# Expert blocks numbered in the order in which they open, rows gathered image by image beside later blocks, finished rows stored from ScalarE's queue

### Which function is being tuned?

```python
logits = xf @ wg + bg                            # xf: 16384 x 128, 8 experts
top_vals, top_idx = jax.lax.top_k(logits, 2)
gate_w = jax.nn.softmax(top_vals, axis=-1)
onehot = jax.nn.one_hot(top_idx, 8)
combine = jnp.einsum('tke,tk->te', onehot, gate_w)
h = jax.nn.relu(jnp.einsum('td,edf->etf', xf, w1) + b1[:, None, :])   # 128 -> 256
y = jnp.einsum('etf,efd->etd', h, w2) + b2[:, None, :]                # 256 -> 128
out = jnp.einsum('etd,te->td', y, combine)
t = t + out
```

### What was edited?

Blocks are numbered in the order in which an image opens them: after each image VectorE keeps, per expert, how many rows and blocks there are so far, and places rows by block number, so that a block's rows lie at a fixed place in xs_dram and only its expert is looked up in a table. All 71 blocks of xs_dram are filled during the attention. As image k can have rows in the first 4k+11 blocks only, its rows are complete once those are stored. A finished block is stored as one piece, in block order, by a DMA that ScalarE issues; SyncE loads rows when their buffer has been gated. GpSimd issues no scatters in the block stage, but gathers each image's two rows per token, 16 indirect DMAs per image, once its blocks are stored and one of three buffers is free. TensorE adds the two rows of a token and turns them in one accumulation, half an image at a time in one bank (which the turned rows of every second block had before); VectorE adds the residual. This is done for 11 images between blocks (after blocks 18, 23, ... 68) and for 5 behind the last block.

```diff
+BLOCKS_FOR = [min(BLOCKS, ((k + 1) * TOK * TOP + EXPERTS * (SLOTS - 1)) // SLOTS) for k in range(IMAGES)]
...
-        xs_dram = dram("xs_dram", (XS_ROWS, ROW))
-        y_dram = dram("y_dram", (Y_ROWS, P))
+        xs_dram = dram("xs_dram", (BLOCKS * SLOTS, ROW))
+        y_dram = dram("y_dram", (BLOCKS * SLOTS, P))
...
+        def y_stores(blocks, n):
+
+            return 16 * ((blocks + YR_BUFS - 1 - n) // YR_BUFS)
+
+
+        SUM_FROM, SUM_EVERY = 18, 5
+        sum_at = {SUM_FROM + SUM_EVERY * k: k for k in range(IMAGES) if SUM_FROM + SUM_EVERY * k < BLOCKS - 1}
+        SUMS_LATE = range(len(sum_at), IMAGES)
...
                                  bias_tab[:, :, :]).then_inc(w_saved, 16)
+                if 0 <= it < len(FILLED_TO):
+                    filled = FILLED_TO[it - 1] if it else 0
+                    if it:
+                        sp.wait_ge(fill_done, filled * 16)
+                    for b in range(filled, FILLED_TO[it]):
+                        sp.dma_start(xs_dram[b * SLOTS:(b + 1) * SLOTS, :].rearrange("(p j) c -> p (j c)", j=SUB),
+                                     a["fill"].rearrange("(p j) c -> p (j c)", j=SUB)).then_inc(fill_done, 16)
...

-            sp.wait_ge(table_done, 1)
-            for e in range(EXPERTS):
-                end = sp.value_load(ends_i[0:1, e:e + 1], min_val=0, max_val=XS_ROWS - SLOTS)
-                sp.dma_start(xs_dram[bass.ds(end, SLOTS), :].rearrange("(p j) c -> p (j c)", j=SUB),
-                             a["fill"][e].rearrange("(p j) c -> p (j c)", j=SUB)).then_inc(fill_done, 16)
-            sp.wait_ge(fill_done, (EXPERTS + 1) * 16)
             for k in range(TOP):
                 sp.wait_ge(sent[k], IMAGES * SENT_INC)
-            sp.wait_ge(score_ready, 2 * IMAGES * STEPS)
             sp.wait_ge(value_done, IMAGES * UNITS)
             sp.wait_ge(w_saved, 32)
+
             def load_rows(b):
-                row = sp.value_load(table_i[0:1, 1, b:b + 1], min_val=0, max_val=XS_ROWS - SLOTS)
                 if b >= XS_BUFS:
-                    sp.wait_ge(y_sent[(b - XS_BUFS) % YR_BUFS], ((b - XS_BUFS) // YR_BUFS + 1) * SUB * 16)
-                sp.dma_start(xs[b % XS_BUFS], xs_dram[bass.ds(row, SLOTS), :].rearrange("(p j) c -> p j c", j=SUB)
+                    sp.wait_ge(y_gated, b - XS_BUFS + 1)
+                sp.dma_start(xs[b % XS_BUFS], xs_dram[b * SLOTS:(b + 1) * SLOTS, :].rearrange("(p j) c -> p j c", j=SUB)
                              ).then_inc(xs_in[b % XS_BUFS], 16)

             def load_weights(b):
-                e = sp.value_load(table_i[0:1, 0, b:b + 1], min_val=0, max_val=EXPERTS - 1)
+                if b == 0:
+                    sp.wait_ge(table_done, 1)
+                e = sp.value_load(table_i[0:1, b:b + 1], min_val=0, max_val=EXPERTS - 1)
                 if b >= W_BUFS:
                     sp.wait_ge(y_done, b - W_BUFS + 1)
                 sp.dma_start(w_buf[b % W_BUFS].bitcast(F32),
@@ -567,18 +578,9 @@
                 if T2_FROM <= b < T2_FROM + T2_BUFS:
                     sp.wait_ge(t2_saved, IMAGES * 16)
                     sp.dma_start(t2_in[b - T2_FROM], t2_dram[b - T2_FROM]).then_inc(t2_in_done, 16)
-
-            for n in range(YR_BUFS):
-                sp.wait_ge(y_sent[n], ((BLOCKS - 1 - n) // YR_BUFS + 1) * SUB * 16)
-            for k in range(IMAGES):
-                if k >= C_BUFS:
-                    sp.wait_ge(summed, k - C_BUFS + 1)
-                sp.dma_start(y_pair[k % C_BUFS].rearrange("p t k c -> p t (k c)"),
-                             y_dram[k * TOK * TOP:(k + 1) * TOK * TOP, :]
-                             .rearrange("(t p k) c -> p t (k c)", p=P, k=TOP)).then_inc(pair_in[k % C_BUFS], 16)
-                if C_BUFS <= k < C_BUFS + IMAGES - T2_BUFS:
-                    sp.wait_ge(result_done, k - C_BUFS + 1)
-                    sp.dma_start(t2_in[k - C_BUFS], t2_dram[k - C_BUFS + T2_BUFS]).then_inc(t2_late, 16)
+            for k in range(T2_BUFS, IMAGES):
+                sp.wait_ge(result_done, HALVES * (k - T2_BUFS + 1))
+                sp.dma_start(t2_in[k - T2_BUFS], t2_dram[k]).then_inc(t2_late, 16)

         @block.gpsimd
         def _(pool):
...

-            for b in range(BLOCKS):
-                pool.wait_ge(y_gated, b + 1)
-                for j in range(SUB):
-                    pool.indirect_dma_start(y_dram[:, :],
-                                            bass.IndirectOffsetOnAxis(ap=xs[b % XS_BUFS][:, j, INDEX_COL:INDEX_COL + 1].bitcast(I32), axis=0),
-                                            y_row[b % YR_BUFS][:, j, :], None).then_inc(y_sent[b % YR_BUFS], 16)
             for k in range(IMAGES):
-                pool.wait_ge(pair_in[k % C_BUFS], (k // C_BUFS + 1) * 16)
-                if k >= 2:
-                    pool.wait_ge(sum_turned, k - 1)
-                pool.tensor_tensor(y_sum[k % 2].rearrange("p (t c) -> p t c", c=P), y_pair[k % C_BUFS][:, :, 0, :],
-                                   y_pair[k % C_BUFS][:, :, 1, :], ALU.add).then_inc(summed, 1)
+                for n in range(YR_BUFS):
+                    pool.wait_ge(y_sent[n], y_stores(BLOCKS_FOR[k], n))
+                if k >= C_BUFS:
+                    pool.wait_ge(sum_turned, HALVES * (k - C_BUFS + 1))
+                for t in range(TILES):
+                    for n in range(TOP):
+                        pool.indirect_dma_start(y_pair[k % C_BUFS][:, t, n, :], None, y_dram[0:BLOCKS_FOR[k] * SLOTS, :],
+                                                bass.IndirectOffsetOnAxis(ap=slot[:, k, n * TILES + t:n * TILES + t + 1],
+                                                                          axis=0)).then_inc(pair_in[k % C_BUFS], 16)

         @block.tensor
         def _(pe):
...

+            pe.wait_ge(pairs_done, 1)
+            pe.matmul(ps[0:1, SIDE_BANK, 0:BLOCKS], pair_expert[:, :], pair_mask[:, :], start=True,
+                      stop=True).then_inc(table_pe, 1)
+
             def turn_block(b):
                 pe.wait_ge(xs_in[b % XS_BUFS], (b // XS_BUFS + 1) * 16)
-                if b >= 2:
-                    pe.wait_ge(x_low_done, b - 1)
+                if b >= 1:
+                    pe.wait_ge(x_low_done, b)
                 for j in range(SUB):
-                    mm = pe.transpose(ps[:, T_BANK + b % 2, j * P:(j + 1) * P], xs[b % XS_BUFS][:, j, 0:P], ident[:, :])
+                    mm = pe.transpose(ps[:, T_BANK, j * P:(j + 1) * P], xs[b % XS_BUFS][:, j, 0:P], ident[:, :])
                 mm.then_inc(turned, 1)

             def three_passes(dst, w, high_at, low_at, high, low, start, stop):
@@ -1004,6 +1012,17 @@
                 for j in range(SUB):
                     mm = pe.transpose(ps[:, Y_BANK, j * P:(j + 1) * P], y_sb[b % 2][:, j * P:(j + 1) * P], ident[:, :])
                 mm.then_inc(y_turned, 1)
+
+            def add_rows(k):
+                pe.wait_ge(pair_in[k % C_BUFS], (k // C_BUFS + 1) * PAIR_INC)
+                for c in range(HALVES):
+                    if HALVES * k + c:
+                        pe.wait_ge(result_done, HALVES * k + c)
+                    for t in range(4):
+                        for n in range(TOP):
+                            mm = pe.matmul(ps[:, C_BANK, t * P:(t + 1) * P], y_pair[k % C_BUFS][:, 4 * c + t, n, :], ident[:, :],
+                                           start=(n == 0), stop=(n == TOP - 1))
+                    mm.then_inc(sum_turned, 1)

             turn_block(0)
             turn_block(1)
...
-            for k in range(IMAGES):
-                pe.wait_ge(summed, k + 1)
-                if k == 0:
-                    pe.wait_ge(h_done, BLOCKS * FT)
-                if k >= 2:
-                    pe.wait_ge(result_done, k - 1)
-                for t in range(TILES):
-                    mm = pe.transpose(ps[:, 2 * (k % 2) + t // 4, (t % 4) * P:(t % 4 + 1) * P],
-                                      y_sum[k % 2][:, t * P:(t + 1) * P], ident[:, :])
-                mm.then_inc(sum_turned, 1)
+                if b in sum_at:
+                    add_rows(sum_at[b])
+            for k in SUMS_LATE:
+                add_rows(k)

         @block.scalar
         def _(act):
...
@@ -1189,11 +1201,18 @@
             def gated(b):
                 act.wait_ge(y_turned, b + 1)
                 if b >= YR_BUFS:
-                    act.wait_ge(y_sent[b % YR_BUFS], (b // YR_BUFS) * SUB * 16)
+                    act.wait_ge(y_sent[b % YR_BUFS], (b // YR_BUFS) * 16)
                 for j in range(SUB):
                     last = act.activation(y_row[b % YR_BUFS][:, j, :], ps[:, Y_BANK, j * P:(j + 1) * P], ACT.Copy,
                                           scale=xs[b % XS_BUFS][:, j, GATE_COL:GATE_COL + 1])
                 last.then_inc(y_gated, 1)
+                act.wait_ge(y_gated, b + 1)
+                act.dma_start(y_dram[b * SLOTS:(b + 1) * SLOTS, :].rearrange("(p j) c -> p j c", j=SUB),
+                              y_row[b % YR_BUFS]).then_inc(y_sent[b % YR_BUFS], 16)
+
```

(201 more changed lines are left out.)

12 lines of the change are left out of this document (removed).

### What does the profiler show before the change?

One profiled execution on the slowest core, in us unless ns is written; L12 is line 12 of the kernel. 1 busy time (PEld: TensorE's weight loads), 2 busy tenths in 40 slices (PEclk: granted clock), 3 DMA queues, 4 the chain that ended last, 5 costly groups with the idle time before them and its releaser, 6 DMA issues.

```text
span 2616.4 us, 33117 instructions
## 1 busy us (share of the span) xinstructions
PE 2214.4 (85%) x11552; PEld 913.2 (35%) x11552; DVE 1878.4 (72%) x2555; ACT 1456.3 (56%) x2833; POOL 1115.3 (43%) x1240
## 2 busy tenths in 40 slices
PE   2599999999999999999999999999986377777744
PEld 1223232333323233333323233332322255555533
DVE  7787888888788888888888888887741555456522
ACT  1167676667666677666667766766663133333320
POOL 4302325344261635435162544532324465656554
PEclk9899999999999999999999999999997588788775
DMA  5403204131322313122221313130120476555549
GB/s 199 129 17 98 90 25 139 34 98 43 98 76 70 106 27 105 34 98 66 89 82 49 106 34 98 50 96 20 52 80 25 134 231 198 165 171 165 167 144 343
DMA packets 109926, 264.83 MB, mean 101 GB/s; under 512 B 23048, under 2 KB 40912, under 8 KB 103184
## 3 DMA queue, kind: packets, MB, share of 16 engines
q1 hardware_dynamic: 87600, 217.77, 26.8%
q0 software_dynamic: 17280, 35.95, 4.0%
q10 hardware_dynamic: 4880, 8.99, 0.9%
HBM read 154.63 MB, written 111.56 MB: 102 GB/s over the span
## 4 chain that ended last, share of the span: by engine, by line
PE 55%; ACT 11%; issue 9%; POOL 8%; DVE 5%; DMA 4%; another core or an unknown queue 4%; SPq 2%; POOLq 0%; ACTq 0%; DVEq 0%
PE ps L857 16%; PE ps L845 15%; PE ps L825 12%; ACT region L1114 8%; DVE row_max L1359 2%; PE ps L802 2%; DMA region<-y_dram 2%; POOL norm_v L625 1%; POOL y_dram L732 1%; POOL region L629 1%; POOL region L628 1%; PE ps L889 1%; PE ps L810 1%; DVE norm L1350 1%
## 5 line engine op out<-in xcount | busy, mean ns | idle before, releaser
L1359 DVE TENSOR_REDUCE row_max<-ps 128x1 f32<-128x1024 f32 x1024 | 1238.3, 1219 | 303.9 <-PE ps L825 242.9
L1114 ACT ACTIVATE region<-ps 128x512 f32<-128x512 f32 x2048 | 1113.0, 595 | 559.3 <-PE ps L845 495.9
L845 PE MATMUL ps<-big 99*128 99x512 bf16 x2048 | 668.6, 387 | 67.0 <-ACT region L1114 23.5
L825 PE MATMUL ps<-big 96*128 96x512 bf16 x2048 | 619.4, 384 | 29.9 <-DMA big<-k_rows 18.8
L857 PE MATMUL ps<-region 128*32 128x512 f32 x4096 | 552.6, 612 | 0.7 <-ACT region L1114 0.7
L845 PEld LDWEIGHTS ps<-big 99*128 99x128 bf16 x2048 | 160.9, 98 | 724.2 <-ACT region L1114 616.6
L732 POOL DMA_INDIRECT y_dram<-region x284 | 271.9, 958 | 199.4 <-ACT region L1194 118.2
L676 POOL DMA_INDIRECT xs_dram<-region,slot x256 | 255.6, 998 | 81.3 <-issue 71.9
L617 POOL TENSOR_TENSOR norm_v<-norm 128x8 f32<-128x8 f32 x32 | 6.7, 210 | 656.8 <-DVE norm L1350 656.7
L825 PEld LDWEIGHTS ps<-big 96*128 96x128 bf16 x2048 | 200.1, 99 | 245.0 <-DVE row_max L1359 32.2
L978 PE MATMUL ps<-big 128*128 128x512 f32 x284 | 139.2, 490 | 112.3 <-DMA big<-w_dram 38.3
(11 more groups left out here) (195 smaller groups left out, 2200.9 us busy)
## 6 DMA issues: line engine op xcount, KB each, us to landing
big<-w_dram SPq DMA_DIRECT2D x71, 514.0 KB
big<-q_rows SPq DMA_DIRECT2D x32, 768.0 KB, 5.6
big<-k_rows SPq DMA_DIRECT2D x32, 768.0 KB, 7.9
region<-xs_dram SPq DMA_DIRECT2D x71, 264.0 KB
region<-y_dram SPq DMA_DIRECT2D x16, 1024.0 KB, 10.3
region<-in_x SPq DMA_DIRECT2D x28, 512.0 KB, 8.5
q_rows<-q_parts SPq DMA_DIRECT2D x16, 768.0 KB
k_rows<-k_parts SPq DMA_DIRECT2D x16, 768.0 KB
```

The lines of the kernel that those rows point to most:

```text
L825: mm = pe.matmul(ps[:, M_BANK + 2 * (n % 2) + c, :], q_stack[k % 2][0:SHIFT_ROW, h, t * P:(t + 1) * P], k_stack[k % 2][0:SHIFT_ROW, h, c * ...
L845: pe.matmul(ps[:, E_BANK + i, :], k_stack[k % 2][:, h, t * P:(t + 1) * P], q_stack[k % 2][:, h, c * BANK:(c + 1) * BANK], start=True, stop ...
L1114: act.activation(probs[:, u % 2, 2 * p + i, :], ps[:, E_BANK + i, :], ACT.Exp, scale=DH ** -0.5).then_inc(exp_done, 1)
L1359: dve.tensor_reduce(row_max[:, n:n + 1], ps[:, at:at + 2, :], AX.XY, ALU.max).then_inc(max_done, 1)
```

### How fast was the old version?

| | us |
|---|---|
| median of 3 runs | 2616.43 (2612.14 to 2619.85) |
| profiled execution, its own time | 2618.21 |
| its span | 2616.4 |
| TensorE busy | 2214.4 |
| VectorE busy | 1878.4 |
| ScalarE busy | 1456.3 |
| GpSimd busy | 1115.3 |

### What was expected?

It took the block loop to be paced by the scatters' landing and weights requested behind it; 2616 - 82 (blocks) + 55 (sums) - 38 (tail) + 4 (front) = 2555 us, range 2510 to 2602.

### Faster or slower?

Run time went up by 1.5%.

The changed kernel takes 2654.33 us (median of 7 runs, 2649.54 to 2664.84) against 2617.58 us for the kernel before (median of 8): ratio 1.0146, with a 95% interval of 1.0128 to 1.0164. It is 37 us slower where 61 us faster was forecast (2616 to 2555 us). The profiled execution has a span of 2647.9 us against 2616.4 us.

What follows compares the result with a forecast made beforehand.

Steps and rivals of the forecast that it cites:

- the gathers as work beside the path: Block stage: only images 14 and 15, gathered behind the loop, were charged, 20 us per image; gathers beside blocks got no term.
- A block without sums: Block loop: without scatters, their landing and one register load, 6.25 us falls to about 5.1 us, saving 82 us over 71 blocks.
- A sum: Block loop: each of 11 images' sums adds 5 us, from 16 matmuls and about 1.2 us hand-over, 55 us in all.
- way to a slower kernel: Block loop: blocks stay at 6.25 us, each sum breaks the pipeline for 9 us, about 2681 us; chance of slower 0.08.
- The single bank for turned rows and the stores from ScalarE: Block loop: the bank costs nothing, its readers finishing during the next block's matmuls; ScalarE has room for one DMA issue.
- The tail: Behind the last block: last two images' gathers, landing, two half sums and a store take 55 to 60 us, 38 us less.
- The front: Before the blocks: a 3.2 us fill goes, about fifteen small VectorE steps precede the last scatters; 4 us more in all.

### Why was the prediction wrong?

**The main cause.** Each gather is a run of 16 indirect DMAs that GpSimd issues back to back, 20 us long. About 5 us into such a run TensorE's semaphore increments, by which it tells the others that a matmul is done, begin to arrive late, until some 3 us after the last issue, and ScalarE and VectorE, which wait for them, stand still, and TensorE behind them; a matmul that ended at 2254.3 us let ScalarE start at 2268.04 us. Undisturbed, the 71 blocks took 261.5 us (measured with all gathers behind them) and a sum added 5 us, so the stage with its 11 sums should take 262 + 55 = 317 us. With only four of the 16 indirect DMAs in each gather it did take 320.9 us. With all 16 it took 505 us: the 13 gathers that start in it cost 188 us, 14 us each. TensorE's clock falls in these waits too: TensorE stood idle from 2258.89 to 2268.78 us, the granted clock was 0.5, the lower of its two levels, from 2262 to 2272 us, and the first matmul behind the wait took 0.80 us, those before it 0.40 us.

With as many bytes in pieces of 512 bytes loaded by plain DMAs from SyncE's queue (neighbouring rows in place of the tokens' own), and sums, banks and stores kept, the kernel took 2438.2 us instead of 2654.3 us.

**The step that failed: the gathers as work beside the path.** The prediction counted the gathers only for images 14 and 15 behind the last block, and put those that run beside blocks at nothing, without a reason. GpSimd does have the time for them; but they cost 188 us, and the cost falls on those who wait for TensorE. The sign was there to be read in the kernel before: of 360 us of its block stage, ScalarE waited 110 us at the second layer for "remote" (a wait that ended when nobody had just finished), up to 10.0 us at a time, beside runs of up to 12 scatters. The same pattern stands in that trace: a second layer that ended at 2491.48 us counted as done at 2498.99 us, 2 us after a run of 12, and four more increments arrived by 2499.21 us. The prediction took the loop to be paced by the scatters' landing and the weights that were requested behind it. But of 104 us for which TensorE stood idle before a layer in the kernel before (2100 to 2500 us), weights ended only 36 us. The waits of 2100 to 2460 us before (engine, line, waited for: us in total, times, longest us):

```profile
ACT region L1186 <- remote: 110.2, 19, 10.0
...
PE ps L978 <- DMA big<-w_dram: 35.4, 14, 4.1
```

**A block without sums: predicted 5.1 us, measured 3.7 us.** The direction was right, the size was not. The prediction divided TensorE's busy time among the blocks, 4.77 us each, but that time was read at a granted clock of 0.79, a mean between the clock's two levels, 1.0 and 0.5 of full speed. With all gathers behind the blocks TensorE was busy for 239.5 of 240 us at a clock of 1.00, and the block took 3.7 us. Taking out the scatters, with their landing and a register load, was worth (436 - 262) / 71 = 2.5 us a block and not 1.15 us, as long as no gathers took their place: 175 us instead of 82 us.

**A sum: predicted 5 us, measured 5 us** (8.7 us for a block with a sum against 3.7 us without, where only four indirect DMAs stood in a gather). The prediction's way to a slower kernel, in which each sum breaks the pipeline for 9 us and the block stays at 6.25 us, did not come true; that its 2681 us lie nearer to the measured time than the forecast is chance.

**The single bank for turned rows and the stores from ScalarE: predicted free, and free.** The blocks ran at 3.7 us with both.

**The tail: predicted 38 us shorter, measured 22 us shorter.** The same late increments stood in it: a half sum that ended at 2602 us was added at 2614.97 us, 3.6 us after the last issue of the gather beside it.

**The front: predicted 4 us longer, measured 15 us shorter.** The first rows were requested at 2055.99 us instead of 2068.74 us; the last exponential of the attention already came 17 us earlier (1978.0 against 1994.8 us). Why the attention ended earlier was not tried. The traces hold one hint: in the kernel before, ScalarE's exponentials waited six times on "remote", 18.7 us in all, and each wait ended 1.1 to 1.4 us after a run of seven or eight scatters; in the changed kernel they waited so once, 2.3 us.

**What is settled and what is open.** It is not the rows' traffic (as many bytes by plain DMAs from SyncE's queue: no late increment at 293 GB/s, and a stage of 336.0 us against the 317 us without gathers), not the sums or the banks (kept in that run), and not indirect DMAs as such: it goes with the length of the run. In bursts of four with a wait for their landing, the same gathers let ScalarE start the second layer's exit within 0.5 us of the matmul's end. In bursts of eight the delay was up to 5.1 us, beside the scatters of the kernel before, in runs of up to 12, up to 8.5 us, in runs of 16 up to 15.3 us. With all gathers behind the blocks, half sums were taken up 21 to 24 us late beside runs of 32, and up to 32.6 us late beside runs of 47 and 48.

By what path a long run reaches TensorE's increments stays open, and whether a long run of plain DMAs from GpSimd would do the same was not tried. The Trainium skill's "DMA: Bandwidth & Descriptors", section "SWDGE vs HWDGE vs iDMA", says that GpSimd computes the descriptors of its DMAs in software and writes them to rings in SBUF, and that DMAs issued from the SP and ACT queues don't use that path; that fits the two queues' difference here (2654.3 against 2438.2 us), but the page names no effect on TensorE, and no run here shows which part of that path does it.

The runs of eight scatters in the attention, 10 us long, show the delay too, only smaller: beside one from 1093.4 us on in the kernel before, increments were on time until 1100.46 us, and then a matmul that ended at 1103.10 us counted as done at 1104.78 us. ScalarE was idle there for at most 1.6 us. Why the delay is smaller there was not tried.

### What carries over to other kernels?

An engine with time to spare isn't free: before work is moved beside a tuned loop, look in the trace for what that kind of work already does to the loop, and a wait that ends "remote" while another engine issues a run of DMAs is such a sign. Long runs of indirect DMAs from GpSimd beside a TensorE pipeline should be shortened, or replaced by plain DMAs from another queue where the rows' places allow it. The shortest burst isn't the best: bursts of four delayed nothing, but with a wait behind each GpSimd itself set the end (2623.6 us, no better than the 2618.7 us of the kernel before), while bursts of eight, with delays of some microseconds, took 2578.5 us against 2614.6 us; both are single runs. A loop's floor is best measured in a stretch where nothing else runs: the first blocks of a stage can show it in the same trace.

### What did the runs show of the hardware that was not expected?

- TensorE's increments for a second layer arrived up to 15.2 us after the recorded end of its last matmul beside runs of 16 indirect DMAs, and one for a half sum 32.5 us late beside a run of 47; behind one delay of 13.7 us, five of them came within 0.22 us. Increments of ScalarE and VectorE were on time beside the same run (VectorE's split at 2256.03 us started 0.03 us after ScalarE's copy).
- The granted clock was 1.00 through 240 us of blocks without gathers, in which TensorE was busy 239.5 us; 0.75 and 0.86 in two windows of 50 us beside gathers, in which it was busy 58% and 61% of the time; and 0.58 in the stretch of gathers alone, in which it was busy 92 of 360 us.
- The block stage moved 390 GB/s in a window where nothing was late, and 164 GB/s beside gathers, so beside gathers it was not the DMAs' rate that held it.
